# Attention: two value products and one sum of probabilities issued together behind every fourth key block, not singly

## The diff under test

`product` and `total` stay as they are; the steps at which they are issued change. In steps 5, 9, 13, ... both products of the four steps that ended with the step before last are issued behind one another, and behind them the sum of the four steps before those. ScalarE's copy of the finished sums moves from one step to four steps behind the copy of the finished products.

```diff
+            def finish(n, u, j):
+                product(n, u, 2 * j)
+                product(n, u, 2 * j + 1)
...
                     if t == 1 and begun:
-                        product(n - 1, (u - 1) % SETS, DUOS - 1)
-                    if t == 2 and begun:
-                        total(n - 1, QUADS - 1)
-                    if t % 2 == 1 and t >= 3:
-                        product(n, u, (t - 3) // 2)
-                    if t % 4 == 2 and t >= 6:
-                        total(n, (t - 6) // 4)
+                        finish(n - 1, (u - 1) % SETS, QUADS - 1)
+                        total(n - 1, QUADS - 2)
+                    if t % 4 == 1 and t >= 5:
+                        j = (t - 5) // 4
+                        finish(n, u, j)
+                        if j >= 1:
+                            total(n, j - 1)
+                        elif begun:
+                            total(n - 1, QUADS - 1)
...
-            product(PAIRS - 1, (PAIRS - 1) % SETS, DUOS - 1)
+            finish(PAIRS - 1, (PAIRS - 1) % SETS, QUADS - 1)
+            total(PAIRS - 1, QUADS - 2)
             total(PAIRS - 1, QUADS - 1)
...
-                    if t == 3 and begun:
+                    if t == 6 and begun:
                         take_sums(n - 1, NQC - 1)
                     if t in TAKE_AT:
                         take_products(n, TAKE_AT[t])
-                    if t - 1 in TAKE_AT:
-                        take_sums(n, TAKE_AT[t - 1])
+                    if t - 4 in TAKE_AT:
+                        take_sums(n, TAKE_AT[t - 4])
```

## The computation

```python
qh = q.reshape(Bb, n, N_HEADS, hd)
kh = k.reshape(Bb, n, N_HEADS, hd)
vh = v.reshape(Bb, n, N_HEADS, hd)
scores = jnp.einsum('bqhd,bkhd->bhqk', qh, kh) / np.float32(np.sqrt(hd))
bias = rel_table[_rel_bucket(n)]
scores = scores + jnp.transpose(bias, (2, 0, 1))[None]
attn = jax.nn.softmax(scores, axis=-1)
ctxv = jnp.einsum('bhqk,bkhd->bqhd', attn, vh).reshape(Bb, n, hid)
```

## Baseline

| what | us |
|---|---|
| median of 3 runs | 4225.34 |
| profiled execution, span | 4226.0 |
| TensorE busy in the span | 3824.0 |
| VectorE busy | 2408.5 |
| GpSimd busy | 1951.7 |
| ScalarE busy | 1562.4 |
| first and last start of a value product | 1310.9 and 3269.8 |

### Profiler output for the unedited kernel

How to read it: one execution, slowest core, us unless ns; L and a number is a source line. 1 busy time by engine, 2 the same in 40 slices (tenths; PEclk the granted TensorE clock), 3 DMA queues, 4 the chain that set the end, 5 groups by cost and what they waited for, 6 DMA issues and landing times. The chain is left out here.

```text
span 4226.0 us, 62615 instructions
## 1 busy us (share of the span) xinstructions
PE 3824.0 (90%) x17892; PEld 2270.9 (54%) x17892; DVE 2408.5 (57%) x4651; ACT 1562.4 (37%) x2665; POOL 1951.7 (46%) x964
## 2 busy tenths in 40 slices
PE   6689989779969999999999999999998459999998
PEld 2567777557744443444444444444442347888887
DVE  3343544434368877777778777787871663222222
ACT  1211111122204655556556555666667112112111
POOL 0034343333303665666656665666667453333333
PEclk8799999889968999999999999999999689999999
DMA  6523132144452220222221222222100961100000
GB/s 234 176 80 98 62 109 69 60 155 161 153 147 53 56 54 15 57 57 59 57 57 25 43 59 57 57 59 44 24 9 13 290 209 51 50 30 30 30 30 30
DMA packets 186271, 328.45 MB, mean 78 GB/s; under 512 B 54879, under 2 KB 69375, under 8 KB 177695
## 3 DMA queue, kind: packets, MB, share of 16 engines
q1 hardware_dynamic: 185997, 325.20, 26.9%
HBM read 215.56 MB, written 109.05 MB: 77 GB/s over the span
## 5 line engine op out<-in xcount | busy, mean ns | idle before, releaser
L1350 POOL TENSOR_TENSOR probs<-probs 128x1024 f32<-128x1024 f32 x512 | 1221.1, 2385 | 875.2 <-ACT probs L1251 875.2
L1251 ACT ACTIVATE probs<-ps 128x512 f32<-128x512 f32 x2048 | 1127.2, 598 | 775.1 <-PE ps L1172 461.4
L1288 DVE TENSOR_REDUCE mx<-ps 128x1 f32<-128x512 f32 x1344 | 885.5, 684 | 184.3 <-PE ps L1166 184.3
L1172 PE MATMUL ps<-q,k 128*128 128x512 f32 x2048 | 901.2, 446 | 42.7 <-ACT probs L1251 33.3
L1166 PE MATMUL ps<-k,q 126*128 126x512 f32 x2048 | 849.8, 428 | 52.2 <-DMA v<-v_d 32.0
L1172 PEld LDWEIGHTS ps<-q,k 128*128 128x128 f32 x2048 | 383.6, 189 | 815.6 <-ACT probs L1251 679.9
L1284 DVE CUSTOM_DVE_ANT_0 trash<-ps,wide 128x512 f32<-128x512 f32 x704 | 474.1, 686 | 157.6 <-PE ps L1166 129.6
L1182 PE MATMUL ps<-probs,v 128*32 128x512 f32 x4096 | 548.9, 608 | 6.0 <-ACT cx L1235 5.6
L1166 PEld LDWEIGHTS ps<-k,q 126*128 126x128 f32 x2048 | 405.3, 198 | 151.0 <-DVE mx L1284 47.6
L1309 DVE TENSOR_TENSOR ps<-ps,wt 128x256 f32<-128x256 f32 (+2 forms) x704 | 306.4, 439 | 145.3 <-PE ps L1172 136.9
L1858 POOL TENSOR_TENSOR u_lo<-u,u_hi 128x512 fp32r<-128x512 f32 x128 | 176.0, 1377 | 447.4 <-DVE u_hi L1808 447.4
(11 more groups left out here) (212 smaller groups left out, 4991.2 us busy)
## 6 DMA issues: line engine op xcount, KB each, us to landing
rb<-ratio_d SPq DMA_DIRECT2D x128, 128.0 KB, 3.0
q<-q_hi_d SPq DMA_DIRECT2D x32, 512.0 KB, 8.6
k<-k_hi_d SPq DMA_DIRECT2D x32, 512.0 KB, 11.2
ctx_t_d<-cx SPq DMA_DIRECT2D x128, 128.0 KB, 2.3
x<-x_d SPq DMA_DIRECT2D x16, 1024.0 KB, 6.5
xt<-in_x_t SPq DMA_DIRECT2D x8, 1024.0 KB, 8.9
xt<-in_x_chunks SPq DMA_DIRECT2D x8, 1024.0 KB, 7.7
y<-in_x_tiles SPq DMA_DIRECT2D x8, 1024.0 KB, 5.5
```

Of the source, the lines that this page charges most:

```text
L1172: pe.matmul(st(u, t, a), k[:, u, a, kt * P:(kt + 1) * P], q[:, u, a, qc * CH:(qc + 1) * CH], start=True, stop=True).then_inc(st_mm, 1)
L1251: act.activation(pe_ring[:, t % RING, a, :], st(u, t, a), ACT.Exp).then_inc(exp_done, 1)
L1288: dve.tensor_reduce(out, s1(u, e), AX.X, ALU.max).then_inc(unit_max, 1)
L1350: pool.tensor_tensor(pp[:, d % ADDED, :, :], pe_ring[:, 2 * d % RING, :, :], pe_ring[:, (2 * d + 1) % RING, :, :], ALU.add).then_inc(added, 1)
```

## A guess before measuring

TensorE was taken to bound the attention; 54 us gained off the diagonal, some 5 given back by the last pair and a few us of waits freed made 4225 - 55, near 4170 us, with 4105 to 4225 in 8 of 10 cases.

## On the chip

The kernel now needs 2.9% more time.

The changed kernel took 4350.5 us, median of four runs (4344.62 to 4351.09), beside 4223.85 us for the kernel before (median of four runs as well). The ratio on record is 1.0288, 95% interval 1.0273 to 1.0303 (the two medians by themselves give 1.0300). It is slower by some 126 us, where 55 us less was forecast.

The account below looks back on a forecast made before the run.

Parts of the forecast that it names:

- A group behind another costs TensorE 0.88 us, and each one merged saves 0.32: TensorE in the attention: a group directly behind another costs about 0.88 us, each one merged saves 0.32 us.
- A plain stretch takes 7.0 us instead of 7.33: Four key blocks away from the diagonal: a 3.4 us break plus 3.1 us behind three-bank rings, about 7.0 instead of 7.33.
- In banded stretches 8.6 us follows, about today's 8.7: Quarter of blocks with wide diagonal bands: VectorE at 1.0 us per matmul gives 8.6 us, about today's 8.7.
- Only two kinds of stretches: The attention's 1860 us as 240 stretches: a quarter banded, three quarters off-diagonal at 0.3 us each, giving 54 us.
- The last pair gives back 5 us: Last pair of heads, with ScalarE alone behind a ring of three: gives back some 5 us.
- Taking products and sums later frees a few us of waits: Finished products and sums in the attention: taking them later frees a few us of waits.
- The strongest way to the other side: Idle time behind the long break 0.4 us longer: off-diagonal stretches 7.4 us, banded 9.2, kernel 4268 us; slower given 0.10.

## Afterwards

### Why the prediction was wrong

The main cause of the slowdown is the length and the place of the break. Two products and a sum behind one another hold TensorE for 2.71 us, a single group 0.99. Of a pair's 64 steps, 18 to 25 and 38 to 45 hold bands that VectorE adds, and at the pair's end VectorE finishes the row maxima of the next pair. In such stretches (a stretch is four steps, the distance of two long breaks) VectorE sets the pace. The long break doesn't fit there: VectorE and ScalarE run dry behind it, and TensorE waits for them afterwards. Over 15 pairs the banded stretches lost 53 us and those around the pair's end 80, and the plain ones gained 20.

The runs that show it: with the band additions left out the grouping cost 27 us instead of 126, and the formerly banded stretches gained. With groups of three only in six places of a pair (of sixteen), none with a band in the four steps before it, the kernel took 4213.24 us, 16 less than the one before. With groups of three right behind the bands as well, at two places, it took 4268.55 us, 38 more than the one before. With the sum issued apart from the two products (breaks of 1.85 and 1.00 us) it took 4204.47 us, ratio 0.9936, again faster than before. That the three banks of the rings are what sets how long a break may be is argued from the waits in the trace; no run had deeper rings.

Point by point:

- *A group behind another costs TensorE 0.88 us, and each one merged saves 0.32.* Right. Three together take 2.71 us, against 0.99 + 2 x 0.88 = 2.75. With two together and one apart, four plain steps took 6.99 us instead of 7.33. The Trainium skill, page "TensorEngine Tiling (Array Packing)", section Key Properties, says that changing the tiling mode drains TensorE; that agrees with a saving for each change between 128x128 and 128x32 matmuls that falls away.
- *A plain stretch takes 7.0 us instead of 7.33.* The mechanism was right, the size too large. The eight plain stretches of a pair went from 58.95 to 57.63 us, 0.17 each instead of 0.3, and there were 120 of them and not 180, since the prediction counted the pair's end as plain. Over 15 pairs that is 20 us of gain, where 54 were put in.
- *In banded stretches 8.6 us follows, about today's 8.7.* This is the step that failed: the prediction put the cost of the break in banded stretches at nothing. The kernel after took 8.69 us there, but the kernel before 7.81 and not 8.7. The difference costs 53 us. No row stands behind the 8.7; it is about what the average over the whole attention (1860 us / 240 = 7.75) leaves for a quarter of the stretches if the others take some 7.4. The 8.6 itself is in part luck. It counts 1.0 us of VectorE's time for each row-maximum matmul, while VectorE's 13.73 us of work in two banded stretches make 0.86, from which the same sum gives some 8.1.
- *Only two kinds of stretches.* This failed too: the end of a pair was not in the sum at all, and it costs most, 80 us. Some 23 us are the bands in steps 58 to 61 and 2 to 5, which took 8.40 and 9.11 us instead of 7.70 and 8.27 (without bands grouping gained 0.1 us in each). Some 34 us are the stretch in which VectorE handles the maxima for about 3 us: TensorE waits 2.72 us instead of 1.37, of which 0.60 come from VectorE's longer cast, then issues three groups in a row, and ScalarE is without work for 7.20 us. Half of these 34 us is there at full clock too (10.2 us against 8.97), and half is the half-rate clock in nine of 14 pairs. Without bands this stretch took 11.68 us against 8.80. The other 22 us are steps 62 to 65, the change of pairs, again with bands.
- *The last pair gives back 5 us.* Right in kind; the sixteenth pair and the two partial ends add 9 us (122 from the first to the last score matmul, 113 in the 15 pairs).
- *Taking products and sums later frees a few us of waits.* Wrong in sign. With the sums late but nothing grouped the kernel took 4250.91 us, ratio 1.0049: some 22 us lost, all at the end of the pair, through VectorE's longer cast and a clock that fell more often. This can be a part of the 126 us that isn't grouping as such.
- *The strongest way to the other side*, an idle time 0.4 us longer behind each break, gave 4268. It named the right actors (three engines that start one after another), and it put the loss mainly in the banded stretches, 0.5 us each. But it kept the 8.7 for today, so it had 0.5 where 0.88 was measured; it had the plain stretches lose 0.07, where they gained 0.17; and the pair's end is not in it.

What stays open: how the 22 us of steps 62 to 65 divide. In the nine pairs in which no loop of the kernel goes round at that place they went from 8.0 to 9.2 us, in the other six from 11.7 to 13.5, partly at a lower clock. And the clock in all: TensorE was granted half rate for 82 us of the attention after and for 27 before. Full rate through those 82 us would have saved at most half of them, 41 us, so the clock can't be the main cause. The 17 us in steps 54 to 57 are the share that was read from rows; the rest was not worked out.

### What to carry to other kernels

Merging small pieces of work on an in-order engine saves its switching cost, and lengthens the time for which the engines behind it get nothing. Compare the length of the merged break with what their rings hold, and do so stretch by stretch. Where another engine sets the pace, small pieces can fill waits, and merging them loses: here 0.88 us in each banded stretch, where a plain one gained 0.17. Issued in breaks of 1.85 and 1.00 us instead of one of 2.71, the same work made the kernel 0.6% faster than before instead of 2.9% slower. An average over stretches with different limits must not be used to infer one of them; read the row.

### What the runs showed of the hardware

- VectorE's small cast of 128x32 fp32 to fp32r took 0.18 us while GpSimd was idle. In each of the 15 times per run that GpSimd's addition was under way it ended 0.035 to 0.045 us after that addition, in all eight kernels traced here. As a rule it lasted 0.83 us in the kernel before, 1.42 in the one after and 1.65 in the one with late sums alone, by how far GpSimd's addition had come. The Trainium skill, "GPSIMD Engine Reference", section Specifications, lists GpSimd's SBUF interfaces as shared with VectorE, with contention when a VectorE instruction runs in a two-port mode or has two SBUF inputs. The traces agree that the two get in each other's way, and add that this cast waited for GpSimd's whole instruction; which mode the cast ran in no run here shows. The row-maximum reductions out of PSUM kept their 0.68 us beside the same additions.
- After 2.5 to 2.7 us in which TensorE stood, the three groups behind took 3.87 to 5.28 us instead of 2.71 in nine of 14 pairs of the kernel after, at a mean granted clock of 0.50 to 0.69; in the other five, after waits as long, the clock stayed at 1.0 and they took 2.71. Without bands the clock was below 0.71 behind all 14 such waits. After waits of 1.95 to 2.19 us (sums late, nothing grouped) it had fallen in seven of 14, and after the 1.14 to 1.39 us of the kernel before in none.
